# A vision layer with routed experts on one core: turned tiles, router and row loads in another order, and the last four tiles summed by matrix products

### What is the reference?

```python
h = patches(x) @ W_tok                                  # 2048 x 768 @ 768 x 192
h = layernorm(h + attention(h))                         # 12 heads of 64, softmax over 16 tokens
scores = h @ gate_w + gate_b;  scores[:, 0] = -1e9
topv, topi = top_k(softmax(scores), 3)                  # 3 of 15 routed experts for each token
combine[t, topi] = topv;  combine[:, 0] = 1             # expert 0 is shared by all
for e in range(16):                                     # fc1 192 x 384, fc2 384 x 192
    y[e] = layernorm_w(gelu(h @ fc1[e] + b1[e])) @ fc2[e] + b2[e]
out = layernorm(h + sum_e combine[:, e] * y[e])
```

### What was edited?

Loads: five region ends are filled before the first row load instead of two, the row numbers of the first four loads are read at once and these loads follow each other, and the weights of experts 13 to 15 are loaded from ScalarE's queue in steps 12 to 20. Order: x tiles 0 to 2 are turned and split earlier, tiles 5 and 6 too, and the last group's router and ranks stand among single parts of steps instead of behind whole ones; the last group's scatters go 3, 2 and 1 instead of 2, 2 and 2. End: tiles 0 to 2 get their third term and `acc` on VectorE and no identity product; tiles 12 to 15 get all three terms as products, and are measured and normed from PSUM.

```diff
 POWERS = 4
+PLAIN = 3
+WHOLE = 12
...
+LATE = 13
+FILLS = 5
...
+def fill_sem(e):
+    return 0 if e < FILLS else e % 3
...
+def fills_of(e):
+    return sum(1 for f in range(e + 1) if fill_sem(f) == fill_sem(e))
...
         ycomb = after("ycomb", [P, NT, ROUTE, D])
-        diag = after("diag", [P, ROUTE - 1, NT, P])
+        diag = after("diag", [P, ROUTE, NT, P])
...
                 row = sp.value_load(vrow_i[0:1, e:e + 1], min_val=0, max_val=(ER - 1) * REGION + TOK)
-                sp.dma_start(XG[bass.ds(row, P), :], ins["spare"]).then_inc(s_fill[e % 3], 16)
-
-            def load_slots(i):
+                sp.dma_start(XG[bass.ds(row, P), :], ins["spare"]).then_inc(s_fill[fill_sem(e)], 16)
+
+            def slot_row(i):
+
+                return sp.value_load(row_i[0:1, i:i + 1], min_val=0, max_val=(ER - 1) * REGION + TOK)
+
+            def load_slots(i, row):
                 b = i % NX
...
                 need(sp, s_di, i - NX + 1)
-                row = sp.value_load(row_i[0:1, i:i + 1], min_val=0, max_val=(ER - 1) * REGION + TOK)
                 sp.dma_start(xg[b][:, :], XG[bass.ds(row, P), :]).then_inc(s_xg[b], 16)
...
             sp.wait_ge(s_av, NT)
-            for e in range(8, 13):
+            for e in range(8, LATE):
                 load_kept2(e)
...
             sp.wait_ge(s_o, NT)
-            for e in range(13, E):
-                load_kept1(e)
-                load_kept2(e)
             load_kept_biases(1, 10, E)
             sp.wait_ge(s_fillrow, 1)
-            fill_end(0)
-            fill_end(1)
+            for e in range(FILLS):
+                fill_end(e)
             sp.wait_ge(s_rows, 1)
+            _, rows = nc.values_load_multi_w_load_instructions(
+                row_i[0:1, 0:NX], engines=(mybir.EngineType.SP,), min_val=0, max_val=(ER - 1) * REGION + TOK,
+                skip_runtime_bounds_check_because="the table holds row numbers inside the regions")
+            sp.wait_ge(s_fill[0], 16 * FILLS)
             for n in range(NB):
                 sp.wait_ge(s_xsc[n], 16 * BT * ROUTE)
-            for i in range(NR):
-                if i < ER:
-                    sp.wait_ge(s_fill[i % 3], 16 * (i // 3 + 1))
-                load_slots(i)
-                if i + 2 < ER:
-                    fill_end(i + 2)
+            for i in range(NX):
+                load_slots(i, rows[i])
+            for i in range(NX, NR):
+                if FILLS <= i + 1 < ER:
+                    fill_end(i + 1)
+                if FILLS <= i < ER:
+                    sp.wait_ge(s_fill[i % 3], 16 * fills_of(i))
+                load_slots(i, slot_row(i))
             for b in range(NY):
...
             step(4)
-            dispatch(NG - 1, 0, 2)
+            dispatch(NG - 1, 0, 3)
             step(5)
-            dispatch(NG - 1, 2, 4)
+            dispatch(NG - 1, 3, 5)
             step(6)
-            dispatch(NG - 1, 4)
+            dispatch(NG - 1, 5)
             step(7)
...
+
+            def load_late(e, part):
+
+                p = PREPS.index(e)
+                if part == 0:
+                    act.wait_ge(s_spill[p % 2], 16 * ((p + 1) // 2))
+                    act.dma_start(W1[:, e, 0:3, :].bitcast(F32), kept1[e]).then_inc(s_kept[e - 3], 16)
+                elif part == 1:
+                    act.dma_start(W1[0:H, e, 3, :].bitcast(F32), kept1[e, 0:H, 2, :]).then_inc(s_kept[e - 3], 16)
+                else:
+                    act.dma_start(W2[:, e, :, :], ins["fc2_w"][e]).then_inc(s_kept[e - 3], 16)
...
                 copy_ot(g_, 1)
+                if g_ == NG - 2:
+                    high(0)
                 copy_qkv(g_ + 1, 8)
...
                 if g_ == NG - 2:
-                    high(0)
+                    high(1)
                 if g_ > 0:
...
             high1(last - 1)
-            high(1)
             act.wait_ge(s_bkept, 32)
             gelu(0)
+            high(2)
             copy_ot(last, 0)
...
             copy_ot(last, 1)
-            high(2)
             copy_g(0)
...
                     act.copy(lnc[:, :, :], p_lnc).then_inc(s_lnc, 1)
+                if HEAD <= it < HEAD + 3 * (E - LATE):
+                    load_late(LATE + (it - HEAD) // 3, (it - HEAD) % 3)
                 if it == CONST_AT - 4:
...
                 act.activation(diag[:, 0, j, :], ident, ACT.Copy, scale=wk[:, j, 0:1]).then_inc(s_diag[0], 1)
+            for j in range(WHOLE, NT):
+                act.activation(diag[:, 2, j, :], ident, ACT.Copy, scale=wk[:, j, 2:3]).then_inc(s_diag[0], 1)
             act.activation(sd2[:, 0:1], eps[:, :], ACT.Sqrt)
...
                 if j == 11:
-                    act.wait_ge(s_f, 4 * (POWERS + 4))
+                    act.wait_ge(s_f, 2 * WHOLE + NT - WHOLE)
                     act.activation(sd2[:, QUADS[1]], mv2[:, QUADS[1], 1], ACT.Sqrt, bias=eps[:, :]).then_inc(s_sd, 1)
...
                     act.wait_ge(s_inv, 6 * ((j - 2 * POWERS) // 4 + 1))
-                act.activation(acc[:, j, 0:D], acc[:, j, 0:D], ACT.Identity, bias=shift2[:, j:j + 1],
-                               scale=rs2[:, j:j + 1]).then_inc(s_fin, 1)
+                act.activation(acc[:, j, 0:D], acc[:, j, 0:D] if j < WHOLE else p_z[j % 8], ACT.Identity,
+                               bias=shift2[:, j:j + 1], scale=rs2[:, j:j + 1]).then_inc(s_fin, 1)
...
-            def combine(j):
-
-                dve.wait_ge(s_z, j + 1)
+            def add_last(j):
+
...
                     dve.wait_ge(s_initd, HEAD // 2)
+                    dve.wait_ge(s_ya, NT)
+                dve.wait_ge(s_yl[load_of(j)], 16 if j < 2 else 32)
                 dve.scalar_tensor_tensor(out=acc[:, j, 0:D], in0=ycomb[:, j, 2, :], scalar=wk[:, j, 2:3],
-                                         in1=p_z[j % 8], op0=ALU.mult, op1=ALU.add).then_inc(s_f, 1)
+                                         in1=acc[:, j, 0:D], op0=ALU.mult, op1=ALU.add).then_inc(s_plain, 1)
+
+            def combine(j):
+
+                dve.wait_ge(s_z, j + 1)
+                if j < PLAIN:
+                    dve.wait_ge(s_plain, j + 1)
+                    dve.tensor_tensor(acc[:, j, 0:D], p_z[j], acc[:, j, 0:D], ALU.add).then_inc(s_f, 1)
+                elif j < WHOLE:
+                    dve.scalar_tensor_tensor(out=acc[:, j, 0:D], in0=ycomb[:, j, 2, :], scalar=wk[:, j, 2:3],
+                                             in1=p_z[j % 8], op0=ALU.mult, op1=ALU.add).then_inc(s_f, 1)
...
-                dve.wait_ge(s_f, 4 * (j // 2) + j % 2 + 1)
-                dve.bn_stats(st2[:, j, :], acc[:, j, 0:D]).then_inc(s_fs, 1)
+                if j < WHOLE:
+                    dve.wait_ge(s_f, 4 * (j // 2) + j % 2 + 1)
+                dve.bn_stats(st2[:, j, :], acc[:, j, 0:D] if j < WHOLE else p_z[j % 8]).then_inc(s_fs, 1)
...
-                two = slice(2 * m, 2 * m + 2)
                 for j in (2 * m, 2 * m + 1):
...
                 if g_ == NG - 2:
+                    low(0)
                     mask_scores(g_ + 1, 0)
...
             mask_scores(last, 1)
-            low(0)
             norm_rows(last - 1)
             sum_scores(last, 1)
+            low(1)
             turn_probs(last, 0)
...
             turn_probs(last, 1)
-            low(1)
             moments(0)
...
             step(3)
-            expert_low(E - 2)
             route_select(last)
             route_order(last)
+            expert_low(E - 2)
             step(4)
+            route_slots(last)
             route_count(last)
-            route_slots(last)
             table_tiles()
...
                     add_constant(j)
-            for m in range(NT // 2):
+            for j in range(PLAIN):
+                add_last(j)
+            for m in range(WHOLE // 2):
                 combine(2 * m)
                 combine(2 * m + 1)
-                if m == POWERS + 2:
-                    invert(0)
                 measure(2 * m)
...
                 finish(m)
+            for j in range(WHOLE, NT):
+                combine(j)
+                measure(j)
+                if j == WHOLE + 1:
+                    finish(j // 2)
+                    invert(0)
+            finish(NT // 2 - 1)
             invert(1)
-            dve.tensor_scalar(acc[:, NT - 2, 0:D], acc[:, NT - 2, 0:D], mv2[:, NT - 2, 0:1], rs2[:, NT - 2:NT - 1],
-                              ALU.subtract, ALU.mult).then_inc(s_last, 1)
-            dve.tensor_scalar(acc[:, NT - 1, 0:D], acc[:, NT - 1, 0:D], mv2[:, NT - 1, 0:1], rs2[:, NT - 1:NT],
-                              ALU.subtract, ALU.mult).then_inc(s_last, 1)
+            for j in (NT - 2, NT - 1):
+                dve.tensor_scalar(acc[:, j, 0:D], p_z[j % 8], mv2[:, j, 0:1], rs2[:, j:j + 1],
+                                  ALU.subtract, ALU.mult).then_inc(s_last, 1)
...
-                if j == 0:
-                    pe.wait_ge(s_xl, NS)
-                    pe.wait_ge(s_initd, HEAD // 2)
-                    pe.wait_ge(s_ya, HEAD)
-                if j == 3:
+                if j == PLAIN:
```

(66 more changed lines are left out.)

### What does the profiler show before the change?

How to read it: one execution, slowest core, us unless ns; L and a number is a source line. 1 busy time by engine, 2 the same in 40 slices (tenths; PEclk the granted TensorE clock), 3 DMA queues, 4 the chain that set the end, 5 groups by cost and what they waited for, 6 DMA issues and landing times.

```text
span 470.5 us, 12133 instructions
## 1 busy us (share of the span) xinstructions
PE 441.6 (94%) x3804; PEld 416.6 (89%) x3804; DVE 330.2 (70%) x1065; ACT 288.5 (61%) x714; POOL 264.7 (56%) x368
## 2 busy tenths in 40 slices
PE   8899999999999999998979899988999999999993
PEld 8798999999999999997868798977999999999892
DVE  2936384756757484769688687869987888887456
ACT  2737373634627273554265577896777888888763
POOL 6103121635536173556376437877877888888980
PEclk9999999999999999999899999999999999999998
DMA  8803415143252523139999335422223333330294
GB/s 322 306 4 96 172 35 194 43 156 149 71 212 91 203 68 143 63 110 365 318 350 324 120 104 138 134 75 68 82 80 86 89 90 91 99 95 2 66 330 142
DMA packets 36956, 66.92 MB, mean 142 GB/s; under 512 B 5837, under 2 KB 24075, under 8 KB 36655
## 3 DMA queue, kind: packets, MB, share of 16 engines
q1 hardware_dynamic: 29502, 47.06, 32.6%
q0 software_dynamic: 5280, 11.12, 6.8%
q10 hardware_dynamic: 2112, 7.96, 4.2%
HBM read 45.42 MB, written 23.77 MB: 147 GB/s over the span
## 4 chain that ended last, share of the span: by engine, by line
PE 55%; issue 13%; POOL 11%; DVE 10%; DMA 4%; SPq 3%; ACT 3%; POOLq 0%; ACTq 0%; DVEq 0%
PE p_qkv L1430 10%; POOL routed L650 7%; PE p_o L1468 6%; PE p_qkv L1438 6%; PE p_o L1461 5%; PE p_row L1380 5%; PE p_qkv L1594 4%; PE p_o L1616 4%; POOL ve L640 2%; PE p_scb L1447 2%; PE p_lg L1483 2%; PE p_qkv L1419 2%; DMA wbuf<-in_w_qkv 1%; PE p_scb L1601 1%; PE p_row L1550 1%
## 5 line engine op out<-in xcount | busy, mean ns | idle before, releaser
L650 POOL DMA_INDIRECT routed<-ysb,didx x62 | 77.2, 1246 | 15.0 <-issue 13.5
L1616 PE MATMUL p_o<-W,gT 128*128 (+1 forms) x420 | 79.8, 326 | 0.0
L1594 PE MATMUL p_qkv<-W,XH 128*128 (+1 forms) x234 | 73.0, 366 | 1.4 <-DVE XL L1145 0.7
L833 ACT ACTIVATE gT<-p_scb,lnc 128x128 f32<-128x128 f32 x186 | 71.5, 460 | 1.0 <-PE p_scb L1601 1.0
L1616 PEld LDWEIGHTS p_o<-W,gT 128*128 128x128 f32 x420 | 66.7, 190 | 0.0
L635 POOL DMA_INDIRECT slots<-acc,idx x48 | 49.5, 1031 | 20.5 <-issue 11.6
L817 ACT ACTIVATE g<-p_qkv 128x384 f32<-128x384 f32 x78 | 38.4, 492 | 34.4 <-PE p_qkv L1594 34.3
L1594 PE MATMUL p_qkv<-W,XL 128*128 (+3 forms) x156 | 53.1, 341 | 0.0
L1430 PE MATMUL p_qkv<-h0hi,wqkv 128*128 128x256 f32 x240 | 49.6, 287 | 0.8 <-ACT kT L769 0.8
L643 POOL TENSOR_TENSOR rs<-ve,consts 128x1 f32<-128x1 f32 x78 | 44.7, 573 | 6.6
L1158 DVE TENSOR_SCALAR g<-g,mv,rs 128x384 f32<-128x384 f32 x78 | 39.0, 500 | 13.2 <-POOL rs L643 12.4
(11 more groups left out here) (236 smaller groups left out, 1032.2 us busy)
## 6 DMA issues: line engine op xcount, KB each, us to landing
xg<-slots SPq DMA_DIRECT2D x62, 130.0 KB, 2.1
kept<-W ACTq DMA_DIRECT2D x13, 576.0 KB, 6.0
W<-kept SPq DMA_DIRECT2D x13, 576.0 KB, 11.4
xin<-in_patches SPq DMA_DIRECT2D x16, 384.0 KB, 5.4
w1raw<-in_fc_w SPq DMA_DIRECT2D x16, 384.0 KB, 3.1
W<-in_fc_w SPq DMA_DIRECT2D x16, 288.0 KB, 11.7
ycomb<-routed SPq DMA_DIRECT2D x16, 288.0 KB, 6.0
slots<-in_spare SPq DMA_DIRECT2D x15, 130.0 KB, 2.5
```

Of the source, the lines that this page charges most:

```text
L650: pool.indirect_dma_start(Y, bass.IndirectOffsetOnAxis(ap=didx[i % NDI][:, 0:1], axis=0), ysb[i % NY][:, :], None, bounds_check=TRASH - 1, ...
L833: last = act.activation(gT[n % 2][:, cols], p_g[:, cols], ACT.Identity, bias=b, scale=w)
L1594: mm = pe.matmul(p_h[h_bank(n)], x, m, start=(k == 0), stop=(k == len(terms) - 1))
L1616: mm = pe.matmul(y, gT[n % 2][:, f * P:(f + 1) * P], c[:, f, :], start=(f == 0 and not last_shared), stop=(f == FC - 1))
```

### What were the times without the change?

| what | before |
|---|---|
| median of 3 runs | 471.1 us (470.94 to 475.39) |
| profiled execution: own time / span | 472.35 / 470.5 us |
| TensorE, VectorE, ScalarE, GpSimd busy | 94%, 70%, 61%, 56% |
| 210 to 220 us: TensorE busy, clock, DMA share | 8.50 of 10 us, 1.00, 0.98 |
| 220 to 230 us | 8.43 of 10 us, 0.83, 1.03 |
| 230 to 240 us | 8.24 of 10 us, 1.00, 1.04 |
| 260 to 300 us | 36.50 of 40 us, 1.00, 0.42 |
| 344 to 441 us | 96.91 of 97 us, 1.00, 0.27 |
| 455 to 460 us | 5.00 of 5 us, 1.00, 1.11 (337 GB/s) |
| 460 to 465 us: TensorE, VectorE busy | 2.42, 4.73 of 5 us |

### What did the forecast say?

TensorE was taken to bound nearly all of the kernel, with gains only where it stands still or runs slow. 471.1 - 6 (hand-over) - 1.5 (behind it) - 2.5 (tail) = 461.1, rounded to 461.0 us, range 456 to 467.

### What happened to the run time?

The kernel now needs 0.67% less time.

The changed kernel takes 469.17 us (median of 20 runs, 466.21 to 472.21) beside 471.94 us for the kernel before, run next to it; the ratio is 0.9933, 95% interval 0.9916 to 0.9950. The gain of some 3 us is clear of noise, and under a third of what was forecast.

The account below looks back on a forecast made before the run.

Parts of the forecast that it names:

- 1.5 us saved behind the first routed tile: Behind the hand-over, eight steps took 21.86 us, 2.6 more than eight times 2.40; 1.5 us of that saved.
- its slower end: Late weight loads on ScalarE's queue collide with row loads, hold experts 13 to 15, delay gelu: about 476 us; chance 0.03.
- rows 5 to 8 us earlier, TensorE can follow: 6 us saved: Hand-over from attention to experts: rows 5 to 8 us earlier, TensorE's idle and slow time about 11 us; 6 saved.
- 2.5 us saved in the tail, since the gather holds the end: Tail: the gather of ycomb at 337 GB/s, not TensorE, will hold the end; 2.5 us saved.

### Why was the prediction wrong: right places, and what was won was partly spent again?

The change was forecast to save 10 us (461.0 us, range 456 to 467); it saved 2.8 us by the medians and 3.1 in the profiled executions. The direction was right, and the size was over three times too large.

**The main cause.** Of the three gains in the sum, half of the first came, none of the second and a fifth of the third. The hand-over from attention to the routed experts was forecast 6 us earlier; the first routed tile is turned 2.95 us earlier, at 264.15 instead of 267.10 us. Behind it nothing was added, because the change sends 2.9 MB of weights through ScalarE's queue in just the steps in which SyncE's small transfers must keep up with TensorE: the row loads, and the fills of the region ends. The end gave 0.5 us for the 2.5 forecast.

**The step "1.5 us saved behind the first routed tile" failed.** The row loads of the kernel before came 2.4 to 2.9 us apart, slower than TensorE's step of 2.40 us, and the ten steps behind tile 0 (from the turning of the first routed tile to that of the eleventh) took 26.87 us instead of 24.0. With four row loads issued together at the start, the prediction credited the new order with 1.5 us of that. It got none: 26.88 us. The table has the profiled executions, one of each kernel. The bare pace of TensorE is 24.0 us for ten steps and 36.1 for fifteen.

| kernel | fills and row loads land in, 266 to 300 us: median, longest | tile 0 turned | ten steps | fifteen steps | granted clock below 0.60, 236 to 256 us |
|---|---|---|---|---|---|
| before | 2.4, 3.1 | 267.10 | 26.87 | 38.89 | never |
| changed | 2.9, 5.4 | 264.15 | 26.88 | 39.30 | 238 to 240, 248 to 250 |
| changed, a third of the gather left out | 3.7, 5.4 | 266.32 | 26.05 | 39.30 | 238 to 240, 248 to 254 |
| changed, the end of before | 3.3, 5.2 | 263.71 | 25.55 | 38.62 | never |
| changed, idle products in three holes | 3.5, 4.5 | 263.50 | 24.40 | 37.81 | never |
| changed, fills two row loads ahead | 3.2, 6.1 | 266.40 | 24.03 | 37.27 | 248 to 254 |
| changed, both of these | 3.0, 6.1 | 263.39 | 24.06 | 37.41 | never |
| changed, weights back on SyncE | 2.4, 3.3 | 265.47 | 24.04 | 36.06 | 238 to 240, 248 to 254 |

Two things are read from it. With the weights back on SyncE, ahead of the fills, the small transfers land as quickly as before and the steps run at the bare pace. So the new order of loads was worth the whole 2.8 us that the kernel before lost there, and the moved weights took it back. In all six executions with the weights moved, the small transfers land late. The loss is not a fixed amount: in the four with the change's own lead, a fill issued one row load before the load that waits for it, it is 1.8 to 3.3 us over fifteen steps. The lead itself is that of the kernel before; under the traffic it is too short. Put two row loads ahead, it leaves 1.2 and 1.4 us.

In the time of the kernel only the longer lead shows: with it alone the kernel takes 465.86 us, a ratio to before of 0.987 against 0.993, some 3 us more than the change itself gave (with the idle products in place as well, it takes 467.08 us beside 467.91, and the intervals overlap). The table accounts for 2 us of this; where the rest comes from stays open. With the weights back the kernel takes 468.54 us, ratio 0.9934, no different from the change; its one profile has the steps at the bare pace but tile 0 1.3 us later.

The prediction had read this danger: its slower end was that the late weights collide with the row loads, hold experts 13 to 15 and delay the gelu, at 11 us and more for each 576 KB load. But the sum had no term for it, and of the three only the collision came: these loads landed in 4.6 us (median), and TensorE never waited for them. The Trainium skill ("DMA: Bandwidth & Descriptors", Queues, rings and completion order) says that each DMA engine takes turns between the queue rows that have work, a packet at a time. By that rule a fill on one queue is slowed by weights on another, and this trace agrees, with landings of up to 5.4 us beside 3.1.

**The step "rows 5 to 8 us earlier, TensorE can follow: 6 us saved" failed in both halves.** The first row load was issued at 260.98 instead of 264.89 us, 3.9 us earlier. Before, it stood behind the last scatter, which took 5.10 us to land in the full stretch. Now five fills stand before it, issued 1.3 us apart, and SyncE's last wait is for a fill, 1.2 us, and no longer for a scatter. With the weights back in the full stretch, and the rest of the change kept, these fills take 4.2 us to land (median) and the first row load is issued at 262.97; so moving the weights brought the rows 2 us forward. But in neither profile did TensorE wait for the rows of tile 0, so these 2 us bought nothing there. With TensorE's holes filled and the later fills two loads ahead, the fills end last on the whole path: the fifth is issued at 257.18 and lands at 260.0, and the rows of tile 0 come at 263.3. That bounds the gain at about 3.7 us in this order of loads.

TensorE itself didn't follow at once either. Its hole of 1.76 us, the wait for GpSimd's and VectorE's norm at the last group, is just as long as before. Reordering TensorE's program closed the holes up to the last group's second attention; the later ones are waits for a chain through the other engines. Two stretches at a granted clock of 0.50 (1.2 GHz), 238 to 240 and 248 to 250 us, stand where the kernel before had one between 220 and 230 us, and a hidden layer in them takes 1.60 us instead of 0.88. They come and go between executions. Four rows of the table have one and the same program up to tile 0 (changed, a third of the gather left out, the end of before, fills two row loads ahead), and with the same hole of 1.76 us one of them never fell below full clock and turned tile 0 at 263.71, while two had the low clock until 254 us and turned it at 266.3 and 266.4. So the low clock costs up to some 2.7 us of an execution, and part of the spread of the changed kernel's times (466.21 to 472.21 us) may be this. What it costs in the median stays open. Filling three holes with idle products kept the clock at 1.00 and brought tile 0 to 263.50 us, but the time, 467.91 us, isn't clearly below the changed kernel's, and on top of the longer fill lead it gave nothing (467.08 beside 465.86 us).

**The step "2.5 us saved in the tail, since the gather holds the end" was wrong in cause and size.** From the first product of the end to the finish the change saves 0.5 us (23.97 to 23.47), and with the old end put back the kernel takes 469.01 us, no different from 469.17. The work behind TensorE shrank as meant: from TensorE's last product to ScalarE's last norm the time falls from 5.0 to 3.1 us. But TensorE's share of the end grew from 15.9 to 17.3 us: four more third terms and three fewer identity products, 0.325 us each, are 0.3 us, and some 1 us are waits for `ycomb`. With eight identity products ahead, in the kernel before, TensorE never waited for `ycomb`; now it starts on the gathered rows at once and waits, 0.42 us already at the third tile. So what was saved by starting without a lead-in went into waits. The gather's bandwidth doesn't hold the end, as the prediction had it: with a third of the gather left out, this stretch of TensorE falls only to 16.1 us and the whole end by 0.7 us. TensorE's products and the gather are nearly level there, so taking work from VectorE could bring little.

**The sum.** Tile 0: 6 forecast, 2.95 measured. Behind it: 1.5 forecast, 0 measured. Between tile 10 and the end 0.3 us were lost again. The end: 2.5 forecast, 0.5 measured. That is 2.95 - 0.3 + 0.5, about 3.1 us, the difference of the two spans. The waits were found where they are; what failed was to take each of them as a sum that one can collect, without asking what ends next behind it.

### What carries over to other kernels?

When a bulk transfer is moved, look at the small transfers in the steps that it moves to, and write down for each how many iterations lie between its issue and the wait for it. That this lead is unchanged says nothing. A lead of one iteration is enough only as long as the transfer lands within it, and a bulk transfer moved into the same steps, on whatever queue, takes that away. Work that runs while an engine would have to wait for a transfer costs nothing, so removing it gains nothing, and shortening one of two engines that are nearly level gains only the difference.

### What did the runs show of the hardware beyond that?

- A transfer of 130 KB that lands in 2.0 to 2.1 us at best took up to 5.4 us in the changed kernel, and up to 6.1 us with the fills issued earlier, beside 576 KB and 288 KB transfers of another engine's queue, at a mean DMA share of only 0.61 (changed kernel, 260 to 300 us). The share doesn't tell of this; the landing times do. The Trainium skill ("DMA: Bandwidth & Descriptors", Anatomy of one DMA) puts a fixed cost of about 2.0 us on each transfer, for GpSimd's path. In the changed kernel these 130 KB transfers of SyncE never landed faster than that between 266 and 300 us, but SyncE's 96 KB stores of the result landed in 1.7 us in the kernel before (median; 2.1 in the changed one).
- The same idle stretch of 1.76 us before the last group's transposes was followed by a granted clock of 0.50 in the changed kernel and by an unbroken 1.00 in the kernel before and in the one with the old end. In these traces the idle time alone doesn't decide it.
